# A recommendation tower: the Gram products in eight pieces among other matmuls

## Chip, core and metric

One core of a Trainium2 chip runs the whole kernel. The metric is the device time of one execution in microseconds, the median over several runs. TensorE multiplies, ScalarE and VectorE move results from PSUM to SBUF and split them, GpSimd starts the gathers, SyncE the other transfers.

## The reference

2,048 samples each look up one row of 128 numbers in each of 26 tables. With the dense input these are 27 vectors a sample; all pairs are multiplied, and the products feed a tower of three layers.

```python
e = jnp.stack([tbl_0[ids[:, 0]], ..., tbl_25[ids[:, 25]]], axis=1)
combined = jnp.concatenate([dense_output[:, None, :], embeddings], axis=1)
interactions = jnp.einsum('bfd,bgd->bfg', combined, combined)
z = jnp.concatenate([dense_output, interactions[:, iu, ju]], axis=1)   # pairs above the diagonal
h = jnp.concatenate([z, r_dense_output], axis=1)
h = jnp.maximum(h @ W_top1 + b_top1, 0.0)
h = jnp.maximum(h @ W_top2 + b_top2, 0.0)
y = h @ W_top3
```

## The kernel before

A pass `b` of a loop handles 256 samples (two tiles `i` of 128); there are eight passes. All five engines run loops of their own and meet at semaphores. A wait against a value that depends on `b` costs the engine's sequencer an instruction or two.

Sixteen tables are gathered by GpSimd, 16 indirect transfers a tile in four groups (L286), and TensorE transposes each group (`transposes`, L610). The other ten tables lie in SBUF, each split into two parts, `hi` and `lo`. VectorE builds one-hot matrices from the ids (`make_table`, L456, two halves a table, four buffers), and TensorE multiplies them with the table (`unit(b, u)`, L600): 16 matmuls of 256 columns, 20 for unit 9. ScalarE copies each result to `emb_t` (`take_onehot`), in which each sample then has its 27 vectors as columns.

`gram_products(b, i, u)` (L629) takes 64 samples: 128 matmuls of 128 rows by 32 columns with 26 moving columns, one bank. The Gram of a pass is four such halves, 512 matmuls, which stand together at the end of the pass; they use the PSUM banks 2, 0, 2, 1 (`GRAM_BANK`). ScalarE copies each half to `gram` (`take_gram`).

The rest of the tower runs one pass behind: `turn` (four groups of transposes, L641) and `turn_pairs` (L650 to L658) bring the products into columns, ScalarE and VectorE split them (`pairs_hi`, `pairs_lo`), `first` (L676) is the first layer, 48 matmuls in two parts around unit 9, `relu_hi` and `relu_lo` follow, and `second` (L690), the second layer with 24 matmuls, runs two passes behind, between units 4 and 5. VectorE's `last_layer` (bias, third layer) follows it between two pairs of one-hot tables.

TensorE keeps the order that the loop at L696 writes out, and the order is the same in each pass except for the parts under `If`. Behind the loop the tail (L733 to L740) finishes the last pass: turns, the second layer of pass 6, `turn_pairs`, both layers of pass 7.

Of the kernel before, what the change touches and what calls it, by code (L numbers as in the profile page):

```python
# [68 lines left out]
H2_BANK = 0  # L69
GRAM_BANK = [[2, 0], [2, 1]]  # L70


SPLIT_PRODUCTS = [(0, 0), (1, 0), (0, 1)]

# [15 lines left out]
def build(nc, dense_t, ids, ids_t, tables, w1, w2, b2, w3, y):  # L90
# [7 lines left out]
    with ctx:  # L98
# [30 lines left out]
        y_sb = sb("y_sb", [P, 2 * AHEAD + TILES])  # L129
# [90 lines left out]
        def _(sp):  # L220
# [49 lines left out]
            sp.dma_start(y.rearrange("(p t) o -> p (t o)", t=TILES), y_sb[:, 2 * AHEAD:]).then_inc(y_stored, 16)  # L270
# [39 lines left out]
        def _(act):  # L310
# [28 lines left out]
            def take_gram(b, i, u):  # L339
                act.wait_ge(gram_ready, b * 4 + (2 * i + u + 1))  # L340
                act.activation(gram[:, :, i, u * HALF_QUADS:(u + 1) * HALF_QUADS],  # L341
                               work_ps[GRAM_BANK[i][u]].rearrange("r (q g) -> r g q", g=SPAN)[:, 0:SIDE, :], ACT.Copy)\
                   .then_inc(gram_moved, 1)
# [25 lines left out]
            for u in range(ONE):  # L369
# [3 lines left out]
                if u == 0:  # L373
                    take_slots(0, 0, 0)
                    take_slots(0, 0, 1)
                if u == 1:
                    take_slots(0, 0, 2)
                    take_slots(0, 0, 3)
# [62 lines left out]
        def _(dve):  # L441
# [57 lines left out]
            def last_layer(b):  # L499
# [10 lines left out]
                dve.tensor_copy(y_sb[:, bass.ds(b * 2 + 2 * AHEAD, 2)], y_pair[:, :]).then_inc(y_made, 1)  # L510
# [37 lines left out]
            dve.sem_inc(y_made, 1)  # L548

            with dve.Fori(1, STEPS) as b:  # L550
                make_table(b, 2)
                make_table(b, 3)
# [4 lines left out]
                with dve.If(b > 1):  # L557
                    last_layer(b - 2)
# [15 lines left out]
            last_layer(LAST - 1)  # L574
# [8 lines left out]
        def _(pe):  # L583
# [5 lines left out]
            pe.sem_inc(h1_lo_made, 2 * AHEAD)  # L589
# [23 lines left out]
            def gram_products(b, i, u):  # L613
                if (i, u) == (0, 0):
# [5 lines left out]
                if (i, u) == (0, 1):  # L620
                    pe.wait_ge(h1_lo_made, b * 2 + (2 * AHEAD - 1))
                if (i, u) == (1, 0):
                    pe.wait_ge(gram_moved, b * 4 + 1)
                if (i, u) == (1, 1):
                    pe.wait_ge(h1_lo_made, b * 2 + 2 * AHEAD)
                for q in range(HALF_QUADS):
                    for j in range(SHARE):
                        sample = (u * HALF_QUADS + q) * SHARE + j
                        mm = pe.matmul(work_ps[GRAM_BANK[i][u]][j * SPAN:(j + 1) * SPAN, q * SPAN:q * SPAN + SIDE],  # L629
                                       emb_t[:, i, sample, :], emb_t[:, i, sample, 1:SLOTS], start=True, stop=True)  # L630
                mm.then_inc(gram_ready, 1)

            def turn(b, n):
                if n == 0:
                    pe.wait_ge(gram_moved, b * 4 + 4)
                if n >= WORK:
                    pe.wait_ge(pairs_act, b * len(TURNS_ACT) + (TURNS_ACT.index(n - WORK) + 1 + AHEAD))
                if n in (0, WORK):
# [26 lines left out]
            def first(b, f):  # L665
                whole = [(3, n) for n in (0, 1)] + [(k, n) for k in range(3) for n in (0, 1)]
                halves = [(k, n) for k in range(2) for n in (2, 3)] + [(k, n) for k in (3, 2) for n in (2, 3)]
                order = (whole, halves)[f]
                if f == 0:
                    pe.wait_ge(dense_lo_made, b + 1)  # L670
                    pe.wait_ge(h2_biased, b + 1)
                for k, n in order:
                    if f == 0 and n == 0 and k in (0, 1):
                        pe.wait_ge(pairs_lo_made, b * 2 + (k + 1 + AHEAD))
                    for w, x in SPLIT_PRODUCTS:
                        mm = pe.matmul(h1_out(n), w1_sb[w][:, k, n * P:(n + 1) * P],  # L676
                                       dense_in[:, x, :] if k == 3 else pairs_in[x][:, k, :],
                                       start=(k, n, w, x) == (*order[0], 0, 0),
                                       stop=(k, n, w, x) == (*order[-1], *SPLIT_PRODUCTS[-1]))
                    if f == 1 and (k, n) in ((1, 3), order[-1]):  # L680

                        mm.then_inc(h1_ready, 1)

            def second(b):
                for t in range(2):
                    for k in range(N1):
                        if t == 0 and k % 2 == 0:
                            pe.wait_ge(h1_lo_made, b * 2 + (k // 2 + 1 + 2 * AHEAD))
                        for w, x in SPLIT_PRODUCTS:
                            mm = pe.matmul(work_ps[H2_BANK][:, t * H2:(t + 1) * H2], h1_in[x][k][:, t * P:(t + 1) * P],  # L690
                                           w2_sb[w][:, k, :], start=k == 0 and (w, x) == (0, 0),
                                           stop=k == N1 - 1 and (w, x) == SPLIT_PRODUCTS[-1])
                mm.then_inc(h2_ready, 1)


            with pe.Fori(0, STEPS) as b:  # L696
                unit(b, 0)
# [90 lines left out]
```

## Time and profile before

| | us |
|---|---|
| median of 3 runs | 401.58 |
| lowest, highest | 399.63, 402.4 |
| span of the profiled execution | 402.4 |
| TensorE matmul busy in it | 354.5 (88%) |
| VectorE busy | 244.5 (61%) |
| GpSimd busy | 249.8 (62%) |
| ScalarE busy | 147.5 (37%) |

The span runs from the first to the last instruction of one execution. Busy time of matmuls is modelled at their ends, so starts and their distances are what to read on TensorE. "PE" is a matmul, "PEld" the load of its weights, "<-issue" marks idle time for which the profile has no releaser. L with a number is a line of the kernel before.

### The profile page before, as it was taken

To read this page: it belongs to the slowest core of one execution; us is meant where nothing else is said; L and a number is where in the kernel's file an instruction comes from. 1 tells how busy PE (TensorE), PEld (TensorE's weight loads), DVE (VectorE), ACT (ScalarE), POOL (GpSimd) and SP (SyncE) were. 2 spreads that over 40 slices of the span, in tenths; PEclk is the share of its full clock that TensorE was granted. 3 is DMA by queue.
4 is the path that set the end of the run, shared out by engine and by line. 5 is a ranking of instruction groups with operands and counts; after the bars stand their busy time and mean duration, and the time that the engine had idled before them with its cause. 6 is when DMAs were issued, how large, how long until landed. Compare 5 with 4: busy or idle time off the path is not lost.

```text
span 402.4 us, 15193 instructions
## 1 busy us (share of the span) xinstructions
PE 354.5 (88%) x6472; PEld 333.6 (83%) x6472; DVE 244.5 (61%) x307; ACT 147.5 (37%) x302; POOL 249.8 (62%) x264
## 2 busy tenths in 40 slices
PE   0446875799989999999999999999999998999996
PEld 0446764799979998999979997999889997999885
DVE  1848982289257756479357746578455935776133
ACT  2336341254325233524235233534234322524421
POOL 4855877777777777777776767667675767500000
PEclk9996988699999999999999999999999999999999
DMA  7999543123232232332232333222232322100000
GB/s 192 251 238 271 179 105 97 52 81 104 80 91 80 78 106 67 85 97 78 80 91 75 84 92 90 81 65 81 69 92 71 93 73 65 46 0 0 0 2 1
DMA packets 20606, 36.04 MB, mean 90 GB/s; under 512 B 7698, under 2 KB 9490, under 8 KB 20596
## 3 DMA queue, kind: packets, MB, share of 16 engines
q1 hardware_dynamic: 12260, 18.84, 17.1%
q0 software_dynamic: 8192, 16.79, 15.4%
q10 hardware_dynamic: 144, 0.26, 0.2%
q8 instruction: 7, 0.11, 0.1%
q14 instruction: 3, 0.02, 0.0%
HBM read 35.87 MB, written 0.01 MB: 89 GB/s over the span
## 4 chain that ended last, share of the span: by engine, by line
PE 80%; issue 8%; POOL 5%; DMA 3%; SPq 2%; DVE 1%; ACT 1%; POOLq 0%
PE oh_ps L600 37%; PE work_ps L629 14%; PE work_ps L676 11%; PE tr_ps L610 6%; PE work_ps L690 6%; POOL emb L286 5%; PE work_ps L641 3%; DMA emb_t<-table 2%; SPq L227 1%; PE work_ps L658 1%; PE work_ps L650 1%; DMA emb<-table,ids_sb 1%; PE work_ps L654 1%; DVE h L507 0%; DVE h L503 0%
## 5 line engine op out<-in xcount | busy, mean ns | idle before, releaser
L286 POOL DMA_INDIRECT emb<-table,ids_sb x256 | 249.0, 973 | 98.7 <-issue 84.9
L456 DVE TENSOR_TENSOR onehot<-ids_b,rows_ps 125x1024 fp32r<-125x1024 int32 (+1 forms) x160 | 190.5, 1242 | 33.5 <-PE oh_ps L600 33.0
L600 PE MATMUL oh_ps<-onehot,hi 125*128 125x256 f32 x656 | 174.6, 302 | 15.8 <-DVE onehot L456 13.6
L600 PE MATMUL oh_ps<-onehot,lo 125*128 125x256 f32 x656 | 166.4, 289 | 0.0
L600 PEld LDWEIGHTS oh_ps<-onehot,hi 125*128 125x128 f32 x656 | 129.3, 197 | 21.9 <-DVE onehot L456 15.5
L600 PEld LDWEIGHTS oh_ps<-onehot,lo 125*128 125x128 f32 x656 | 129.5, 197 | 0.0
L320 ACT ACTIVATE emb_t<-oh_ps 128x256 f32<-128x256 f32 x80 | 51.3, 641 | 116.5 <-PE oh_ps L600 114.9
L629 PE MATMUL work_ps<-emb_t 128*32 128x26 f32 x4096 | 57.4, 197 | 12.0 <-issue 5.5
L629 PEld LDWEIGHTS work_ps<-emb_t 128*32 128x32 f32 x4096 | 48.3, 111 | 21.9 <-issue 19.4
L610 PE MATMUL tr_ps<-ident,emb 128*128 128x128 f32 x256 | 35.9, 283 | 14.7 <-DMA emb<-table,ids_sb 10.2
L336 ACT ACTIVATE emb_t<-tr_ps 128x512 f32<-128x512 f32 x64 | 43.6, 752 | 2.2 <-PE tr_ps L610 2.2
L610 PEld LDWEIGHTS tr_ps<-ident,emb 128*128 128x128 f32 x256 | 29.9, 146 | 16.4 <-issue 11.7
L496 DVE SCALAR_TENSOR_TENSOR top_in<-work_ps,top_in 128x512 fp32r<-128x512 f32 x16 | 11.0, 689 | 53.3 <-ACT top_in L363 53.3
L676 PE MATMUL work_ps<-top_in,w_hi 128*128 128x256 f32 x192 | 38.1, 283 | 0.1
L341 ACT ACTIVATE gram<-work_ps 128x416 f32<-128x416 f32 x32 | 16.6, 518 | 51.1 <-PE work_ps L629 51.1
L676 PEld LDWEIGHTS work_ps<-top_in,w_hi 128*128 128x128 f32 x192 | 31.3, 190 | 0.3 <-DVE top_in L490 0.3
L363 ACT ACTIVATE top_in<-work_ps 128x512 fp32r<-128x512 f32 x16 | 9.6, 601 | 47.7 <-PE work_ps L676 47.4
L676 PE MATMUL work_ps<-top_in,w_lo 128*128 128x256 f32 x96 | 27.1, 282 | 0.0
L690 PE MATMUL work_ps<-w_hi,top_in 128*128 128x256 f32 x128 | 24.7, 285 | 1.1 <-ACT pairs L349 0.6
L690 PEld LDWEIGHTS work_ps<-w_hi,top_in 128*128 128x128 f32 x128 | 20.5, 191 | 1.7 <-ACT pairs L349 0.9
L480 DVE COPY pairs<-work_ps 128x40 f32<-128x40 f32 (+4 forms) x40 | 6.6, 216 | 19.5 <-PE work_ps L641 19.5
L676 PEld LDWEIGHTS work_ps<-top_in,w_lo 128*128 128x128 f32 x96 | 18.3, 190 | 0.0
(49 smaller groups left out, 206.1 us busy)
## 6 DMA issues: line engine op xcount, KB each, us to landing
ids_b<-ids_t SPq DMA_DIRECT2D x39, 256.0 KB, 3.3
emb<-table,ids_sb POOLq DMA_INDIRECT x256, 2.5
emb_t<-table SPq DMA_DIRECT2D x7, 448.0 KB
dense_sb<-dense_t SPq DMA_DIRECT2D x8, 128.0 KB
emb<-table SPq DMA_DIRECT2D x2, 448.0 KB
gram<-w SPq DMA_DIRECT2D x1, 768.0 KB, 25.1
pairs<-table SPq DMA_DIRECT2D x1, 560.0 KB
pairs<-w SPq DMA_DIRECT2D x1, 512.0 KB, 3.9
```

What stands on the lines that cost most here:

```text
L286: pool.indirect_dma_start(emb[:, i, s, :], None, tables[t], bass.IndirectOffsetOnAxis(ap=ids_sb[:, i, t:t + 1], axis=0),).then_inc(gathere ...
L320: act.activation(emb_t[:, :, :, FIRST_ONEHOT + u], oh_ps[u % 2][:, 0, :].rearrange("d (t p) -> d t p", t=2), ACT.Copy)\
L336: act.activation(emb_t[:, i, :, 1 + GROUP * g:1 + GROUP * (g + 1)], tr_ps[g % 2][:, :, :].rearrange("d f p -> d p f"), ACT.Copy).then_inc( ...
L341: act.activation(gram[:, :, i, u * HALF_QUADS:(u + 1) * HALF_QUADS], work_ps[GRAM_BANK[i][u]].rearrange("r (q g) -> r g q", g=SPAN)[:, 0:S ...
L456: dve.tensor_tensor(onehot[:, n % ONEHOT_BUFFERS, 0:h, :], ids_b[0:CHUNK_ROWS, u, :].unsqueeze(1).to_broadcast([CHUNK_ROWS, h, PAIR]), row ...
L496: dve.scalar_tensor_tensor(lo_part, work_ps[H1_BANK[f]].rearrange("p (a n) -> p a n", a=2), 0.0, hi_part.bitcast(f32), ALU.max, ALU.subtra ...
L600: mm = pe.matmul(oh_ps[u % 2][:, 0, :], part[:, CHUNK_BASE[u] + chunk, :], onehot[:, (HALVES * u + s) % ONEHOT_BUFFERS, c, :], start=chunk ...
L610: t = pe.transpose(tr_ps[g % 2][:, k, :], emb[:, i, s, :], ident[:, :])
L629: mm = pe.matmul(work_ps[GRAM_BANK[i][u]][j * SPAN:(j + 1) * SPAN, q * SPAN:q * SPAN + SIDE], emb_t[:, i, sample, :], emb_t[:, i, sample, ...
L641: t = pe.transpose(work_ps[TURN_BANK[n]][:, k * P:(k + 1) * P], gram[:, 2 * m:2 * m + 2, :, :].rearrange("f a t q -> f (a t q)"), ident[:, :])
L676: mm = pe.matmul(h1_out(n), w1_sb[w][:, k, n * P:(n + 1) * P], dense_in[:, x, :] if k == 3 else pairs_in[x][:, k, :], start=(k, n, w, x) = ...
L690: mm = pe.matmul(work_ps[H2_BANK][:, t * H2:(t + 1) * H2], h1_in[x][k][:, t * P:(t + 1) * P], w2_sb[w][:, k, :], start=k == 0 and (w, x) = ...
```

## The change

The Gram of a pass is issued in eight pieces of 64 matmuls. Between them stand the four quarters of the first layer of pass b-1, units 0 and 1 of pass b+1, and the two halves of the second layer of pass b-1. So units 0 and 1 of pass 0 stand ahead of the loop, `second` runs one pass behind instead of two, and `last_layer` comes at the end of VectorE's pass. All Gram halves use bank 2; each waits for the copy of the one before. VectorE makes tables 0 to 3 of pass b+1 in pass b. ScalarE's order follows.

```diff
-H2_BANK = 0
-GRAM_BANK = [[2, 0], [2, 1]]
+H2_BANK, GRAM_BANK = 0, 2
+FIRST_STEPS = [(3, 0), (3, 1)] + [(k, n) for k in range(3) for n in (0, 1)]
+FIRST_STEPS += [(k, n) for k in range(2) for n in (2, 3)] + [(k, n) for k in (3, 2) for n in (2, 3)]
...
             with act.Fori(1, STEPS) as b:
                 take_onehot(b, 0)
+                take_onehot(b, 1)
+                put_dense(b)
                 take_slots(b, 0, 0)
                 take_slots(b, 0, 1)
-                take_onehot(b, 1)
+                take_turn(b - 1, 0)
+                take_onehot(b, 2)
                 take_slots(b, 0, 2)
                 take_slots(b, 0, 3)
-                put_dense(b)
-                take_onehot(b, 2)
-                take_turn(b - 1, 0)
...
+                take_onehot(b, 9)
+                take_gram(b, 0, 0)
                 relu_hi(b - 1, 0)
-                take_onehot(b, 9)
+                take_gram(b, 0, 1)
                 relu_hi(b - 1, 1)
                 dense_hi(b)
-                for i in range(2):
-                    for u in range(2):
-                        take_gram(b, i, u)
+                take_gram(b, 1, 0)
+                take_gram(b, 1, 1)
...
+            make_table(1, 2)
+            make_table(1, 3)
             with dve.Fori(1, STEPS) as b:
-                make_table(b, 2)
-                make_table(b, 3)
                 take_turn(b - 1, 1)
                 make_table(b, 4)
                 take_turn(b - 1, 3)
                 make_table(b, 5)
-                with dve.If(b > 1):
-                    last_layer(b - 2)
                 make_table(b, 6)
                 make_table(b, 7)
                 for f in range(2):
                     pairs_lo(b - 1, f)
                 make_table(b, 8)
                 make_table(b, 9)
-                relu_lo(b - 1, 0)
                 with dve.If(b < LAST):
                     make_table(b + 1, 0)
-                relu_lo(b - 1, 1)
+                    make_table(b + 1, 1)
+                for f in range(2):
+                    relu_lo(b - 1, f)
                 dense_lo(b)
                 with dve.If(b < LAST):
-                    make_table(b + 1, 1)
+                    make_table(b + 1, 2)
+                    make_table(b + 1, 3)
+                last_layer(b - 1)
...
-            def gram_products(b, i, u):
+            def gram_products(b, i, u, part):
...
-                if (i, u) == (0, 1):
-                    pe.wait_ge(h1_lo_made, b * 2 + (2 * AHEAD - 1))
-                if (i, u) == (1, 0):
-                    pe.wait_ge(gram_moved, b * 4 + 1)
-                if (i, u) == (1, 1):
-                    pe.wait_ge(h1_lo_made, b * 2 + 2 * AHEAD)
-                for q in range(HALF_QUADS):
+                elif part == 0:
+                    pe.wait_ge(gram_moved, b * 4 + (2 * i + u))
+                for q in range(part * HALF_QUADS // 2, (part + 1) * HALF_QUADS // 2):
...
+            def first_begun(b):
+                pe.wait_ge(dense_lo_made, b + 1)
+                pe.wait_ge(pairs_lo_made, b * 2 + (2 + AHEAD))
...
+            unit(0, 0)
+            unit(0, 1)
             with pe.Fori(0, STEPS) as b:
-                unit(b, 0)
                 transposes(b, 0, 0)
                 transposes(b, 0, 1)
-                unit(b, 1)
-                transposes(b, 0, 2)
-                transposes(b, 0, 3)
-                unit(b, 2)
                 with pe.If(b > 0):
                     turn(b - 1, 0)
                     turn(b - 1, 1)
+                unit(b, 2)
+                transposes(b, 0, 2)
+                transposes(b, 0, 3)
                 unit(b, 3)
                 with pe.If(b > 0):
                     turn(b - 1, 2)
                     turn(b - 1, 3)
                 unit(b, 4)
-                with pe.If(b > 1):
-                    pe.wait_ge(pairs_act, b * len(TURNS_ACT) + AHEAD)
-                    second(b - 2)
                 unit(b, 5)
...
                 transposes(b, 1, 3)
-                with pe.If(b > 0):
-                    first(b - 1, 0)
                 unit(b, 9)
                 with pe.If(b > 0):
-                    first(b - 1, 1)
-                for i in range(2):
-                    for u in range(2):
-                        gram_products(b, i, u)
+                    first_begun(b - 1)
+                    first(b - 1, range(0, 4))
+                gram_products(b, 0, 0, 0)
+                with pe.If(b > 0):
+                    first(b - 1, range(4, 8))
+                gram_products(b, 0, 0, 1)
+                with pe.If(b > 0):
+                    first(b - 1, range(8, 12))
+                gram_products(b, 0, 1, 0)
+                with pe.If(b > 0):
+                    first(b - 1, range(12, 16))
+                gram_products(b, 0, 1, 1)
+                with pe.If(b < LAST):
+                    unit(b + 1, 0)
+                gram_products(b, 1, 0, 0)
+                with pe.If(b < LAST):
+                    unit(b + 1, 1)
+                gram_products(b, 1, 0, 1)
+                with pe.If(b > 0):
+                    second(b - 1, 0)
+                gram_products(b, 1, 1, 0)
+                with pe.If(b > 0):
+                    second(b - 1, 1)
+                gram_products(b, 1, 1, 1)
             for n in range(NT):
                 turn(LAST, n)
-            pe.wait_ge(pairs_act, STEPS * len(TURNS_ACT) + AHEAD)
-            second(LAST - 1)
             turn_pairs(LAST)
-            for f in range(2):
-                first(LAST, f)
-            second(LAST)
+            first_begun(LAST)
+            first(LAST, range(len(FIRST_STEPS)))
+            for t in range(2):
+                second(LAST, t)
```

## Rows read from the trace of the kernel before

**Rows 1.** The page, part 4: the chain that ended last, shares by engine.

```profile
PE 80%; issue 8%; POOL 5%; DMA 3%; SPq 2%; DVE 1%; ACT 1%; POOLq 0%
```

**Rows 2.** Windows of L629: length, PE and PEld busy, clock, DMA share, GB/s.

```profile
sum 48.65, PE 43.84 PEld 36.36; mean PE 7.31 PEld 6.06
...
376.65:381.11 4.46, 4.46 (x512) 4.46 (x512) 1.00 0.00 0
```

**Rows 3.** Windows of L629 again, the beginnings of the bursts of passes 1 and 6.

```profile
109.77:110.43 0.66, 0.66 (x70) 0.66 (x74) 1.00 0.35 99
...
332.05:332.72 0.67, 0.67 (x61) 0.64 (x63) 1.00 0.34 98
```

**Rows 4.** Timeline, weight loads, pass 0: start, length, what, [idle before].

```profile
62.91 1.19 PEld L629 LDWEIGHTS work_ps<-emb_t 128*32 128x32 f32 x99 [1.17 <-issue]
64.28 0.59 PEld L629 LDWEIGHTS work_ps<-emb_t 128*32 128x32 f32 x49 [0.17 <-issue]
66.74 1.12 PEld L629 LDWEIGHTS work_ps<-emb_t 128*32 128x32 f32 x95 [1.87 <-issue]
68.05 0.57 PEld L629 LDWEIGHTS work_ps<-emb_t 128*32 128x32 f32 x32 [0.19 <-issue]
70.84 1.90 PEld L629 LDWEIGHTS work_ps<-emb_t 128*32 128x32 f32 x128 [2.23 <-issue]
74.46 1.73 PEld L629 LDWEIGHTS work_ps<-emb_t 128*32 128x32 f32 x109 [1.71 <-issue]
```

**Rows 5.** DMA queues in 62.9 to 77 us: packets, MB, share.

```profile
q8 instruction: 4, 0.07, 2.1%
```

**Rows 6.** DMA queues in 0 to 62.9 us.

```profile
q8 instruction: 2, 0.03, 0.2%
```

**Rows 7.** DMA queues in 79 to 384.2 us, all of them.

```profile
q0 software_dynamic: 6624, 13.58, 16.4%
q1 hardware_dynamic: 6768, 8.55, 9.6%
q14 instruction: 2, 0.02, 0.0%
```

**Rows 8.** DMA queues in 384.2 to 384.7 us.

```profile
q8 instruction: 1, 0.02, 16.6%
```

**Rows 9.** Timeline, TensorE around the turn of the pairs in pass 3.

```profile
180.64 0.60 PE L650 MATMUL work_ps<-ident,pairs 128*128 128x128 f32 x4
181.17 0.41 PE L654 MATMUL work_ps<-ident,pairs 64*64 64x64 f32 x4
181.51 0.68 PE L658 MATMUL work_ps<-ident,pairs 128*64 128x64 f32 x8
182.12 0.39 PE L600 MATMUL oh_ps<-onehot,hi 125*128 125x256 f32 x1
182.34 0.28 PE L600 MATMUL oh_ps<-onehot,lo 125*128 125x256 f32 x1
```

**Rows 10.** Timeline, weight loads at the end of the loop in pass 3.

```profile
206.85 0.23 PEld L629 LDWEIGHTS work_ps<-emb_t 128*32 128x32 f32 x11 [0.18 <-issue]
207.49 0.19 PEld L600 LDWEIGHTS oh_ps<-onehot,hi 125*128 125x128 f32 x1 [0.41 <-issue]
```

**Rows 11.** Windows of TensorE, unit 6 to first layer: pass 1, sum of passes 2-7.

```profile
93.81:101.33 7.52, 7.52 (x66) 1.00 0.31 96
...
sum 49.67, PE 49.67; mean PE 8.28
```

**Rows 12.** The chain that ended last, from 381 us: start, length, what.

```profile
381.34 0.53 ACT gram L341
...
384.23 3.14 PE work_ps L690 x24
```

**Rows 13.** Windows of TensorE in pass 0: length, PE busy, clock, DMA share, GB/s.

```profile
53.90:57.80 3.90, 1.63 (x14) 1.00 0.30 78
57.90:61.20 3.30, 3.30 (x17) 0.50 0.39 101
```

More of the change, by code:

```diff
@@ L128, in build @@
         y_pair = sb("y_pair", [P, 2])
-        y_sb = sb("y_sb", [P, 2 * AHEAD + TILES])
+        y_sb = sb("y_sb", [P, TILES])
         pairs_in = [top_in[:, 1:4, a, :] for a in range(2)]
@@ L372, in _ @@
                 take_onehot(0, u)
-                if u == 0:
+                if u == 1:
                     take_slots(0, 0, 0)
                     take_slots(0, 0, 1)
-                if u == 1:
+                if u == 2:
                     take_slots(0, 0, 2)
@@ L588, in _ @@
             pe.sem_inc(pairs_lo_made, AHEAD)
-            pe.sem_inc(h1_lo_made, 2 * AHEAD)
+            pe.sem_inc(h1_lo_made, AHEAD)
             pe.sem_inc(pairs_act, AHEAD)
@@ L611, in transposes @@
                 t.then_inc(transposed, 1)
-            def gram_products(b, i, u):
-                if (i, u) == (0, 0):
+            def gram_products(b, i, u, part):
+                if part == 0 and (i, u) == (0, 0):
                     pe.wait_ge(onehot_moved, b * ONE + (ONE + AHEAD))
@@ L619, in gram_products @@
                     pe.wait_ge(pairs_lo_made, b * 2 + (AHEAD - 1))
-                if (i, u) == (0, 1):
-                    pe.wait_ge(h1_lo_made, b * 2 + (2 * AHEAD - 1))
-                if (i, u) == (1, 0):
-                    pe.wait_ge(gram_moved, b * 4 + 1)
-                if (i, u) == (1, 1):
-                    pe.wait_ge(h1_lo_made, b * 2 + 2 * AHEAD)
-                for q in range(HALF_QUADS):
+                elif part == 0:
+                    pe.wait_ge(gram_moved, b * 4 + (2 * i + u))
+                for q in range(part * HALF_QUADS // 2, (part + 1) * HALF_QUADS // 2):
                     for j in range(SHARE):
                         sample = (u * HALF_QUADS + q) * SHARE + j
-                        mm = pe.matmul(work_ps[GRAM_BANK[i][u]][j * SPAN:(j + 1) * SPAN, q * SPAN:q * SPAN + SIDE],
+                        mm = pe.matmul(work_ps[GRAM_BANK][j * SPAN:(j + 1) * SPAN, q * SPAN:q * SPAN + SIDE],
                                        emb_t[:, i, sample, :], emb_t[:, i, sample, 1:SLOTS], start=True, stop=True)
-                mm.then_inc(gram_ready, 1)
+                if part == 1:
+                    mm.then_inc(gram_ready, 1)
             def turn(b, n):
@@ L635, in turn @@
                     pe.wait_ge(gram_moved, b * 4 + 4)
+                if n == 2:
+                    pe.wait_ge(h2_biased, b + 1)
                 if n >= WORK:
                     pe.wait_ge(pairs_act, b * len(TURNS_ACT) + (TURNS_ACT.index(n - WORK) + 1 + AHEAD))
-                if n in (0, WORK):
+                if n != 1:
                     pe.sem_inc(turn_begun, 1)
@@ L663, in h1_out, with first @@
                 return work_ps[H1_BANK[n // 2]][:, (n % 2) * PAIR:(n % 2 + 1) * PAIR]
[L665 to L674, printed above, removed]
+            def first(b, steps):
+                for step in steps:
+                    k, n = FIRST_STEPS[step]
                     for w, x in SPLIT_PRODUCTS:
@@ L677, in first, with second @@
                                        dense_in[:, x, :] if k == 3 else pairs_in[x][:, k, :],
-                                       start=(k, n, w, x) == (*order[0], 0, 0),
-                                       stop=(k, n, w, x) == (*order[-1], *SPLIT_PRODUCTS[-1]))
-                    if f == 1 and (k, n) in ((1, 3), order[-1]):
+                                       start=step in (0, 8) and (w, x) == (0, 0),
+                                       stop=step in (7, 15) and (w, x) == SPLIT_PRODUCTS[-1])
+                    if step in (11, 15):
                         mm.then_inc(h1_ready, 1)
[L684 to L693, printed above, removed]
+            def first_begun(b):
+                pe.wait_ge(dense_lo_made, b + 1)
+                pe.wait_ge(pairs_lo_made, b * 2 + (2 + AHEAD))
+            def second(b, t):
+                for k in range(N1):
+                    if t == 0 and k % 2 == 0:
+                        pe.wait_ge(h1_lo_made, b * 2 + (k // 2 + 1 + AHEAD))
+                    for w, x in SPLIT_PRODUCTS:
+                        mm = pe.matmul(work_ps[H2_BANK][:, t * H2:(t + 1) * H2], h1_in[x][k][:, t * P:(t + 1) * P],
+                                       w2_sb[w][:, k, :], start=k == 0 and (w, x) == (0, 0),
+                                       stop=k == N1 - 1 and (w, x) == SPLIT_PRODUCTS[-1])
+                if t == 1:
+                    mm.then_inc(h2_ready, 1)
+            unit(0, 0)
+            unit(0, 1)
             with pe.Fori(0, STEPS) as b:
-                unit(b, 0)
                 transposes(b, 0, 0)
                 transposes(b, 0, 1)
-                unit(b, 1)
-                transposes(b, 0, 2)
-                transposes(b, 0, 3)
-                unit(b, 2)
                 with pe.If(b > 0):
```

7 lines of the change are left out of this document (3 added, 4 removed).

## The prediction

> **What bounds the kernel now.** I read the chain that ended last first. TensorE holds 80% of the span and "issue", time in which an engine waits for nothing that the profile shows, another 8% [rows 1]. So whatever TensorE's own instruction stream loses is lost to the end, and the other engines count only where they make it wait.
>
> Second, the Gram phase by windows. Six bursts (passes 1 to 6, 512 matmuls each) take 48.65 us, 8.11 each; the burst of pass 7 takes 4.46 [rows 2]. The clock is 1.00 in both, and the last one has no gathers beside it (DMA share 0.00). Between groups of weight loads in a burst stands idle put down to issue, 0.18 us ahead of the last eleven of pass 3 [rows 10]. So some 3.65 us a pass are not matrix work: instructions arrive late while gathers run. The beginning of a burst is better: in the first 0.66 and 0.67 us of passes 1 and 6 stand 70 and 61 matmuls [rows 3]; over the six passes 64 matmuls at the start of a burst take 0.65 us.
>
> Third, pass 0, where the code is met for the first time. The weight loads run 148 (99 and 49), then stop 1.87 us, 127 (95 and 32), stop 2.23, 128, stop 1.71, and 109 to the end [rows 4]. 128 loads with their 128 matmuls are 256 instructions of 64 bytes, 16 KB. In just this stretch the instruction queue q8 moves four packets, 0.07 MB, that is 16 KB each [rows 5]; two came before [rows 6]. From 79 to 384.2 us q8 is not among the queues at all: seven trips round the loop of some 1,690 TensorE instructions (809 matmuls, as many loads, and waits), with nothing reloaded [rows 7]. The next q8 packet comes at 384.2 to 384.7 [rows 8], about 30 instructions behind the loop's end. I read that as pages of 256 instructions, the next one asked for on entering a page and kept. Six loads and the two that a start needs make eight pages resident. And the last 109 loads of pass 0 put the loop's end 218 + 5 = 223 instructions into a page: some 33 before the next boundary.
>
> **The change part by part.** The sum is made against the profiled span, 402.4 us; the median of the three runs is 0.8 lower.
>
> *Gram in pieces of 64.* Each piece has 1.4 to 1.9 us of wide matmuls ahead of it, so it starts with instructions at hand as a burst does now: 8 x 0.65 = 5.2 instead of 8.11, -2.9 a pass, -17.4 in passes 1 to 6. Bounds: 8 x 0.56 (the pace of pass 7 for 64) gives -3.6; no better than now, 0.
>
> *Seams.* How 128x32 and 128x128 matmuls change places is seen only under waits, so I bound it. Nearest rows: four transposes with 0.11 between starts begin at 180.64, the 64x64 ones at 181.17, 0.09 late; four with 0.065 put the next at 181.43, it starts at 181.51; eight more end at 182.03, the one-hot matmul starts at 182.12 and its successor 0.22 after it instead of 0.12 [rows 9]. So entering costs 0.09, leaving 0.09 + 0.10: 0.28 a piece. From above, the seam at the loop's end now takes 0.51 from the last Gram start to the first weight load with its branch and waits [rows 10], and entering at most 0.26: 0.76 a piece. I take 0.28 (the nearer rows: a skip test is one sequencer instruction, which fits into the drain). Seven more pieces: 1.96; less 0.17, since unit 9 and its copy no longer stand right ahead of the Gram; plus 0.2 at three exits which read new wait values (two units, second layer): +2.4 a pass, +14.4 in six.
>
> *VectorE.* `last_layer` moves from among the one-hots to the pass's end. Where it stands now it makes units 6 to 8 late: the stretch from unit 6 to the first layer takes 8.28 in each of passes 2 to 7 (49.67 for six), and 7.52 in pass 1, which has no `last_layer` [rows 11]. -0.76 x 6 = -4.6. Unit 5 then follows unit 4 directly; its second half has about 0.1 us to spare by the same durations, 0 is taken. The tables made early hide under the Gram phase.
>
> *One bank.* A half needs its predecessor's copy, 0.53 of ScalarE [rows 12] and about 0.25 around it. 1.4 us of first layer, a unit or second layer covers it. In pass 7 no unit stands between, so one wait of 0.8 is open; the other seams there (five more pieces at 0.28, less 0.17) give 1.2, so pass 7 costs +2.0.
>
> *Pass 0.* Two bank waits (1.6), six taken skips, and unit 2 of pass 1 reaching ScalarE's weight work some 2 us too early; against that, two units stand in page stops that now idle. Taken as 0, between -3 and +4.
>
> *The end.* The second layer of pass 6 leaves the tail. Its 24 matmuls start at 384.23, the last ends 3.14 later [rows 12], and `turn_pairs` can start 0.17 ahead of that end: -2.97. The first layer of pass 7 now waits for both `pairs_lo` ahead of its dense steps: six matmuls at 0.12 lose their cover, +0.7. Together -2.25.
>
> Without anything else: -17.4 + 14.4 - 4.6 + 2.0 - 2.25 = -7.9, so 394.5 of span, 393.7.
>
> *The loop's place.* Units 0 and 1 of pass 0 stand ahead of the loop: 64 instructions; five more skip tests make it longer. Its end moves from 33 before the boundary to over 30 behind it. Each trip then enters the eighth page, asks for a ninth and jumps back into the first. Nothing in the trace shows a ninth page held beside the first. If there is no place for it, the first is gone at every jump back. Price: in pass 0 a page was usable 4.1 and 3.6 us after the one ahead of it (66.74 to 70.84, 70.84 to 74.46) [rows 4]; I take 3.9, open, as nothing is queued behind a jump. TensorE then idles long enough to lose its clock: after a 3.9 us stretch with 1.63 busy the granted clock was 0.50 (1.2 GHz) for 3.3 us, in which 17 matmuls stand in place of 27 [rows 13]: 1.3. Within the pass each page is asked for again; 256 instructions of pieces and wide work last 4.1 to 4.6 us, so this hides but for 0.3. Together 5.5 x 7 jumps = +38.5. From below 3.4 x 7 = +24 (no clock lost, no page seams); from above two fetches in a row, the unwanted page's first, +66.
>
> By the Trainium skill ("Runtime: NRT & Kernel Launch", Instruction fetch mechanics) TensorE's instruction memory holds 2,048 instructions, refilled in blocks of 256, and a taken branch to a target outside what is held waits for a fetch. By that there are exactly eight pages and the case above decides; the trace agrees on the block and on at least eight, and shows no ninth. By the same page's other sentence, that the memory keeps only two blocks, today's loop would reload at every trip; the trace, without one q8 packet in 305 us, contradicts that.
>
> I take the ninth page as having no place: loads that stopped at just eight resident, and a request on entry that the tail shows. 402.4 - 7.9 + 38.5 = 433.0; less 0.8, 432.
>
> **The rivals.**
> 1. *The loop still fits* (more than eight pages, or the jump comes ahead of the request). For it: nothing evicted yet. Against: 384.2. It gives 393.7, faster by 2%. This is the one on the other side; it decides if no q8 packet comes in steady passes.
> 2. *It fits, and seams cost about half of the bound*, 0.5 a piece: 3.9 a pass x 6 + 3.1 in pass 7 = +26.5 against the savings' -24.3: 404, no change. The change then does not do what it says: instruction time given back at seams. For it: TensorE's ends are modelled, and skip tests follow Gram matmuls that queue little.
> 3. *It fits, and seams cost 0.76*: 5.75 x 6 + 4.4 = +38.9, less 24.3: 416. Against it: three size changes cost under 0.2.
> 4. *One bank as a wait in steady passes*: 0.8 against a cover of 1.4 or more; it would need ScalarE 0.6 late. Given no chance of its own.
>
> **How the numbers follow.** First-page loss 0.62; rival 1 0.18; rival 2 0.10; rival 3 0.10. About 1% is what a measurement here can tell from no change. Faster 0.18, same 0.10, slower 0.72. The likeliest case has a range of its own of 415 to 458: -7.9 with +/-3 for pass 0 and the terms above, and between 24 and 66 for seven jumps, of which the top is thin. The range given must reach to the others until 2 in 10 are out: 394 to 458 takes in rivals 2 and 3 and half of rival 1, and leaves out its lower half and two fetches in a row.
>
> **What would show it.** Packets on q8 in every pass and an idle of 3 to 5 us of issue behind the last Gram piece, ahead of the first transposes, then a stretch at clock 0.50: the first-page loss. No q8 packet between pass 0 and the tail refutes it and my time with it. Gram pieces of 64 at 0.65 each confirm the supply term, at 1.0 refute it. Starts 0.2 apart at an entry and 0.15 plus 0.22 at an exit confirm the seams. Units 6 to 8 without waits on VectorE: the 7.52. `turn_pairs` 2.9 us behind the last Gram matmul: the tail.

## The result, and the profile after

| | before | after |
|---|---|---|
| median of 10 runs, us | 401.38 | 447.91 |
| lowest, highest | 399.63, 402.79 | 439.46, 449.95 |
| ratio, 95% interval | | 1.104 [1.098, 1.109] |
| span of the profiled execution | 402.4 | 446.4 |
| granted clock, mean | | 0.918 |

The ratio and its interval go by the changed kernel's four faster executions (439.5 to 445.1 us, middle 443.3); the other eight, the profiled one among them, took 447.0 to 450.0.

The change makes the kernel 10% slower. The forecast was 432, in a range of 394 to 458. The page of the changed kernel, its engines, the two largest queues with the instruction queue, and the chain of waits by engine, is

```profile
PE 370.2 (83%) x6472; PEld 349.2 (78%) x6472; DVE 245.5 (55%) x307; ACT 147.7 (33%) x302; POOL 251.0 (56%) x264
...
q1 hardware_dynamic: 12260, 18.84, 15.3%
q0 software_dynamic: 8192, 16.79, 14.0%
q8 instruction: 61, 1.00, 1.0%
...
PE 75%; issue 11%; POOL 5%; DMA 3%; DVE 2%; ACT 2%; SPq 2%; DVEq 0%; POOLq 0%; ACTq 0%
```

61 packets on q8 where the kernel before has 7, and "issue" up from 8% to 11% of the chain [rows 1]. Between 79 and 384 us the kernel before moved none [rows 7]. Now a pass reloads nine: the queue in the pass from 178.7 to 229.3 us, and then in the 2 us that begin with the branch at the end of that pass:

```profile
q8 instruction: 9, 0.15, 1.3%
```
```profile
q8 instruction: 2, 0.03, 7.7%
```

Where the branch is, the timeline of the weight loads (pass 3) shows the stop, and the windows of TensorE's stretch behind the stop of pass 2 show what follows it (columns: length, busy time and instructions of PE, PEld, DVE, ACT and POOL, clock, DMA share, GB/s):

```profile
228.49 0.87 PEld L629 LDWEIGHTS work_ps<-emb_t 128*32 128x32 f32 x64
234.11 1.57 PEld L614 LDWEIGHTS tr_ps<-ident,emb 128*128 128x128 f32 x8 [4.74 <-issue]
235.66 1.51 PEld L645 LDWEIGHTS work_ps<-ident,gram 128*128 128x128 f32 x8
```
```profile
183.70:188.00 4.30, 4.29 (x20) 4.30 (x21) 0.57 (x4) 1.88 (x6) 1.21 (x2) 0.50 0.01 4
```

The last Gram piece of a pass is followed by 4.7 us without a weight load, and then eight loads of 128 columns take 1.57 us, for the engine runs at half its clock (0.50, 1.2 GHz). The loop's branch itself lasts 4.35 to 4.93 us in the sequencer's records at the ends of passes 1 to 6, and 0.21 at the end of pass 0; in the kernel before it lasts 0.21 to 0.22 each time. From the last Gram start of a pass to the first transpose it is 4.7 to 5.3 us at those six ends and 0.5 at the free one.

The 44.0 us of the two spans by stretch, marked by the first Gram matmul of passes 1 and 7. In the kernel before these are 109.77 [rows 3] and 376.65 [rows 2]. After, the windows of the Gram's line at these marks are

```profile
110.11:110.71 0.60, 0.60 (x64) 0.60 (x64) 1.00 0.26 68
409.36:409.96 0.60, 0.60 (x64) 0.60 (x64) 1.00 0.00 0
```

- To the mark of pass 1: +0.3, but 36 first-layer matmuls (4.3 us at 0.12) that stood ahead of the mark now stand behind it: +4.6.
- Six passes between the marks: 299.3 against 266.9, 49.9 each against 44.5: +32.4.
- From the mark of pass 7 to the end: 37.0 against 25.75, less the same 4.3: +7.0.

### The profile page after: what moved, and what is told of

Its sections match the earlier page's. It is cut to its first block, busy times and chain, and to the rows that moved or that the text cites. A ratio compares the mean times of both kernels' runs of the same rounds, so it can differ in the third digit from the quotient of the medians.

```text
span 446.4 us, 15209 instructions
## 1 busy us (share of the span) xinstructions
PE 370.2 (83%) x6472; PEld 349.2 (78%) x6472; DVE 245.5 (55%) x307; ACT 147.7 (33%) x302; POOL 251.0 (56%) x264
## 4 chain that ended last, share of the span: by engine, by line
PE 75%; issue 11%; POOL 5%; DMA 3%; DVE 2%; ACT 2%; SPq 2%; DVEq 0%; POOLq 0%; ACTq 0%
PE oh_ps L604 33%; PE work_ps L673 12%; PE work_ps L629 11%; PE tr_ps L614 7%; PE work_ps L690 6%; POOL emb L289 5%; PE work_ps L645 3%; DMA emb_t<-table 2%; SPq L230 1%; PE work_ps L662 1%; PE work_ps L654 1%; DVE onehot L460 1%; DMA emb<-table,ids_sb 1%; PE work_ps L658 1%; ACT gram L344 1%
## 5 line engine op out<-in xcount | busy, mean ns | idle before, releaser
L604 PE MATMUL oh_ps<-onehot,hi 125*128 125x256 f32 x656 | 176.6, 305 | 22.1 <-DVE onehot L460 15.0
L604 PE MATMUL oh_ps<-onehot,lo 125*128 125x256 f32 x656 | 169.7, 294 | 0.0
L604 PEld LDWEIGHTS oh_ps<-onehot,hi 125*128 125x128 f32 x656 | 133.7, 204 | 25.3 <-issue 12.8
L604 PEld LDWEIGHTS oh_ps<-onehot,lo 125*128 125x128 f32 x656 | 133.9, 204 | 0.0
L614 PE MATMUL tr_ps<-ident,emb 128*128 128x128 f32 x256 | 41.3, 312 | 39.6 <-issue 28.8
L614 PEld LDWEIGHTS tr_ps<-ident,emb 128*128 128x128 f32 x256 | 34.2, 162 | 41.1 <-issue 40.0
L629 PE MATMUL work_ps<-emb_t 128*32 128x26 f32 x4096 | 56.5, 196 | 7.1 <-issue 3.4
L629 PEld LDWEIGHTS work_ps<-emb_t 128*32 128x32 f32 x4096 | 46.7, 111 | 18.4 <-issue 5.5
L673 PE MATMUL work_ps<-top_in,w_hi 128*128 128x256 f32 x192 | 41.3, 293 | 0.0
L673 PEld LDWEIGHTS work_ps<-top_in,w_hi 128*128 128x128 f32 x192 | 32.4, 194 | 0.5
L690 PE MATMUL work_ps<-w_hi,top_in 128*128 128x256 f32 x128 | 27.3, 295 | 1.4 <-issue 0.9
L507 DVE TENSOR_TENSOR h<-work_ps,b_sb 128x512 f32<-128x512 f32 x8 | 5.5, 692 | 29.6 <-PE work_ps L690 29.6
L645 PE MATMUL work_ps<-ident,gram 128*128 128x128 f32 x104 | 18.5, 333 | 0.7 <-ACT gram L344 0.7
```

The costliest lines, as they stand in the source:

```text
L604: mm = pe.matmul(oh_ps[u % 2][:, 0, :], part[:, CHUNK_BASE[u] + chunk, :], onehot[:, (HALVES * u + s) % ONEHOT_BUFFERS, c, :], start=chunk ...
L614: t = pe.transpose(tr_ps[g % 2][:, k, :], emb[:, i, s, :], ident[:, :])
L629: mm = pe.matmul(work_ps[GRAM_BANK][j * SPAN:(j + 1) * SPAN, q * SPAN:q * SPAN + SIDE], emb_t[:, i, sample, :], emb_t[:, i, sample, 1:SLOT ...
L645: t = pe.transpose(work_ps[TURN_BANK[n]][:, k * P:(k + 1) * P], gram[:, 2 * m:2 * m + 2, :, :].rearrange("f a t q -> f (a t q)"), ident[:, :])
```

## Experiments

All times are medians; the kernel before ran beside each (401.7 to 402.1 in its runs), and the ratios are to it. The loop's place is tested first, then the seams, then the head of the kernel.

### The code moved by products ahead of the loop

```diff
             pe.wait_ge(consts_made, len(row_i) + 1)
+            for _ in range(N):
+                pe.matmul(work_ps[0][:, 0:8], ident[:, :], ident[:, 0:8], start=True, stop=True)
```

The changed kernel with N = 72:

> The changed kernel with 72 small matmuls (144 instructions) on TensorE ahead of its loop, while TensorE waits for the first table anyway. By the count of instructions the loop's start moves from some 130 instructions into the first page of 256 to some 18 into the second; its end stays in the eighth. Page theory: the loop's pages and the one behind it are eight in all, none is lost, the branch at the loop's end takes about 0.2 us again and no instruction packet moves in steady passes; six jumps at about 6.2 us are saved, so 447.9 - 37 = 411, and 394 to 415 as the range. Rival seams (piece changes and skip tests make the kernel slow): nothing changes, 446 to 450. Rival wait (the transposes behind the jump wait for gathers or a copy): nothing changes either.

453.6 us, ratio 1.128 [1.122, 1.133]. The stop stayed. Its page and its weight loads at the end of a pass:

```profile
q8 instruction: 62, 1.02, 1.0%
```
```profile
238.36 1.57 PEld L616 LDWEIGHTS tr_ps<-ident,emb 128*128 128x128 f32 x8 [4.61 <-issue]
```

The changed kernel with N = 24:

> The same with 24 small matmuls (48 instructions): the start stays in the first page (some 178 into it) and the end in the eighth. It is the control for the small matmuls themselves. Page theory: slow as the changed kernel, 445 to 451, with the long branch at six jumps. If the small matmuls help by warming TensorE or in another way, this run is faster too, near 411.

460.8 us, ratio 1.146 [1.141, 1.151], so above the 445 to 451 that I expected; 71 packets on q8. Here the branch is long at the end of pass 0 too (3.9 us), so seven jumps, and the turn behind it waits a second time:

```profile
88.04 1.57 PEld L616 LDWEIGHTS tr_ps<-ident,emb 128*128 128x128 f32 x8 [4.16 <-issue]
91.25 0.93 PEld L647 LDWEIGHTS work_ps<-ident,gram 128*128 128x128 f32 x5 [1.65 <-issue]
```

The kernel before, N = 24 and N = 8:

> The kernel before, nothing changed but 24 small matmuls (48 instructions) ahead of the loop. Its loop ends some 33 instructions ahead of the eighth page; with 48 more it ends 15 behind the boundary, its start stays in the first page. Page theory: the first page is lost at the jump of every pass but the first, six jumps at 4.4 us plus what the halved clock takes (1 to 2 us each), and page stops inside the long Gram burst (up to 2 us each, four pages a pass, as in pass 0): 401.4 + 33 to + 75, so 434 to 476. Rival seams and rival wait: 401 to 403.

> The kernel before with 8 small matmuls (16 instructions) ahead of the loop: its end stays 17 ahead of the boundary. Page theory: 401 to 403, the same as before. If the small matmuls themselves cost something, it shows here.

N = 24: 439.9 us, ratio 1.096 [1.091, 1.101]. N = 8: 402.5 us, ratio 1.002 [0.999, 1.004]. Sixteen small products more, at a place where TensorE has time to spare, cost 37 us. With N = 24 q8 moves 35 packets, and the weight loads at the ends of passes 1 and 2 are

```profile
115.72 0.24 PEld L631 LDWEIGHTS work_ps<-emb_t 128*32 128x32 f32 x14 [0.18 <-issue]
120.95 0.29 PEld L602 LDWEIGHTS oh_ps<-onehot,hi 125*128 125x128 f32 x1 [4.99 <-issue]
...
167.00 1.93 PEld L631 LDWEIGHTS work_ps<-emb_t 128*32 128x32 f32 x128 [1.57 <-issue]
170.81 0.34 PEld L631 LDWEIGHTS work_ps<-emb_t 128*32 128x32 f32 x17 [1.89 <-issue]
171.49 0.29 PEld L602 LDWEIGHTS oh_ps<-onehot,hi 125*128 125x128 f32 x1 [0.16 <-issue]
```

I had expected six long jumps; every other jump is long: 4.99 us idle behind pass 1, then nine packets with stops inside the Gram (1.57 and 1.89), a free jump behind pass 2, a pass without a packet, and so on. Nothing but the place of the code differs between these two kernels, so the price of the changed kernel's loop does not need its Gram pieces.

The run with N = 72 missed because I had counted a product as two instructions. The traces hold 144 weight loads and 144 matmuls for 72 products: with plain float32 operands a product is two of each. So N = 72 moved the code by 288 instructions, N = 24 by 96, N = 8 by 32. By the count of the forecast (before: end of the loop 33 ahead of the boundary behind page 7) this gives

| kernel | loop starts | loop ends | pages with the one behind the end | long jumps |
|---|---|---|---|---|
| before | page 1 | 33 before page 8 | 8 | none |
| before, N = 8 | page 1 | 1 before page 8 | 8 | none |
| before, N = 24 | page 1 | 63 into page 8 | 9 | passes 1, 3, 5 |
| after | 130 into page 1 | 39 into page 8 | 9 | passes 1 to 6 |
| after, N = 24 | 226 into page 1 | 135 into page 8 | 9 | passes 0 to 6 |
| after, N = 72 | 162 into page 2 | 71 into page 9 | 9 | passes 1 to 6 |

The ends can be checked in the stops of pass 0: behind the last stop of its Gram stand 109 weight loads in the kernel before, 125 with N = 8, 29 with N = 24 and 16 in the changed kernel, two instructions each, and some five more to the branch. The starts rest on the count alone, and a dozen instructions more or less would change no row.

### The changed kernel where its loop fits

```diff
+            for _ in range(42):
+                pe.matmul(work_ps[0][0:8, 0:8], ident[:, 0:8], ident[:, 0:8], start=True, stop=True)
```

> The changed kernel with 42 products of 8x8 float32 ahead of the loop; each is two weight loads and two matmuls in the trace, so 168 instructions and not 84. (The runs with 72 and 24 such products, 128x8, moved the code by 288 and 96, not by 144 and 48: by that count the start of the loop lay 418 and 226 instructions into the code, the end 71 into page 9 and 135 into page 8, and in both the loop and the page behind its end touch nine pages.) With 168 the start lies about 42 into page 2 and the end about 207 into page 8, 49 ahead of the boundary: pages 2 to 9, eight. First-page theory: the branch at the loop's end takes 0.21 us in every pass, q8 moves no packet from pass 1 to the end of pass 7, no stretch at half clock behind a jump, passes about 6.2 us shorter than the changed kernel's 49.9, so 43.7; in all 448 - 37 = 411, up to 415 if the products hold up the first units. Rival (the loop of the changed kernel does not fit wherever it lies): branches of 4 to 5 us and nine packets a pass, 448 to 454.

407.1 us, ratio 1.012 [1.007, 1.017] (expected 411): 40.9 us less than the changed kernel's median and 36.3 less than the middle of its faster executions, with 168 instructions more. The queues from 87 to 388.8 us, all of them, and the weight loads at the end of pass 4:

```profile
q0 software_dynamic: 6432, 13.19, 15.8%
q1 hardware_dynamic: 6768, 8.55, 9.7%
q14 instruction: 2, 0.02, 0.0%
```
```profile
262.29 0.89 PEld L631 LDWEIGHTS work_ps<-emb_t 128*32 128x32 f32 x64
263.60 0.86 PEld L616 LDWEIGHTS tr_ps<-ident,emb 128*128 128x128 f32 x8 [0.42 <-issue]
```

No q8 packet, 0.42 idle in place of 4.74, and the eight loads in 0.86 in place of 1.57. The branch lasts 0.21 every time. This is the result that settles the main term, and the kernel in which the other terms can be read. What 42 products cost by themselves was not measured; eight cost the kernel before nothing clear of the noise (402.5 against 402.0).

### The size of a piece

The same kernel with four pieces of 128 matmuls:

```diff
                 with pe.If(b > 0):
                     first_begun(b - 1)
-                    first(b - 1, range(0, 4))
+                    first(b - 1, range(0, 8))
                 gram_products(b, 0, 0, 0)
-                with pe.If(b > 0):
-                    first(b - 1, range(4, 8))
                 gram_products(b, 0, 0, 1)
...
```

> The kernel of the run before (42 small products ahead of the loop), but the Gram in four pieces of 128 matmuls, between them two quarters of the first layer together, units 0 and 1 together, the second layer whole. The loop gets a few instructions shorter, so it fits if that one fits. In the kernel before, the first 128 of a burst take 1.7 to 1.9 us against 2 x 0.65 for two pieces of 64: supply +2.0 a pass. If a piece costs 0.28 to 0.38 of seams (forecast), four fewer give -1.1 to -1.5: +0.5 to +0.9 a pass, 3 to 5 us slower than with eight pieces. If a seam costs 0.76 a piece: -3.0, so 1.0 a pass and 6 us faster.

401.1 us, ratio 0.997 [0.994, 1.001]: 6 us faster than with eight pieces, where I expected 3 to 5 slower. TensorE in pass 4:

```profile
239.29 1.53 PE L631 MATMUL work_ps<-emb_t 128*32 128x26 f32 x128
240.75 0.39 PE L675 MATMUL work_ps<-top_in,w_hi 128*128 128x256 f32 x1
240.97 0.28 PE L675 MATMUL work_ps<-top_in,w_lo 128*128 128x256 f32 x1
...
243.79 1.90 PE L631 MATMUL work_ps<-emb_t 128*32 128x26 f32 x128
245.75 0.38 PE L606 MATMUL oh_ps<-onehot,hi 125*128 125x256 f32 x1
245.96 0.28 PE L606 MATMUL oh_ps<-onehot,lo 125*128 125x256 f32 x1
```

Over passes 2 to 6, 128 matmuls take 1.61 us from the first to the last start, and 64 in the kernel with eight pieces take 0.72: two pieces of 64 gain 0.18, not 0.5, so 0.7 a pass. A seam is an entry of 0.21 in place of a step of 0.12; an exit of 0.12 to 0.26 (0.12 at 240.75, 0.25 at 245.75), 0.16 in the mean, where a Gram step is 0.01; and a second step of 0.22 in place of 0.12. That is 0.09 + 0.15 + 0.10 = 0.34. Four fewer give -1.4 a pass, with +0.7 of supply -0.7, and the interval from one pass's first Gram matmul to the next is 42.90 against 43.60. The rival (0.76 a seam, 6 us faster) has the time right and the seam wrong: both its terms were too large, 0.76 for 0.34 and 0.5 for 0.18, and their difference hides it. The starts in the rows decide.

### The head of the kernel

In the changed kernel, in the one whose loop fits and in the one with four pieces, TensorE stands idle ahead of unit 2 of pass 1. The rows of the three, in this order:

```profile
82.64 1.04 PE L645 MATMUL work_ps<-ident,gram 128*128 128x128 f32 x8
86.40 0.39 PE L604 MATMUL oh_ps<-onehot,hi 125*128 125x256 f32 x1 [2.73 <-DVE onehot L460]
```
```profile
90.29 0.39 PE L606 MATMUL oh_ps<-onehot,hi 125*128 125x256 f32 x1 [3.00 <-DVE onehot L460]
```
```profile
81.78 1.48 PE L647 MATMUL work_ps<-ident,gram 128*128 128x128 f32 x8
84.99 0.39 PE L606 MATMUL oh_ps<-onehot,hi 125*128 125x256 f32 x1 [1.73 <-DVE onehot L460]
```

The table came last: with four pieces it was done at 84.94, ScalarE's copy of unit 0, which the next expectation names, at 84.30. Both stand behind the same work. VectorE makes tables 2 and 3 of pass 1 behind the low parts of two weights, and these wait for ScalarE's splits, which stand behind the fourth copy of the Gram of pass 0. Before, units 0 and 1 of pass 1 lay in between. The edit, in the kernel with four pieces and in the kernel before:

```diff
             for i in range(2):
                 for u in range(2):
+                    if (i, u) == (1, 0):
+                        act.wait_ge(w1_summed, 1)
+                        act.activation(w1_sb[0][:, 3, :], w1_dense, ACT.Copy).then_inc(w_hi_made, 1)
+                        act.wait_ge(w2_ready, 16)
+                        act.activation(w2_sb[0][:, :, :], w2_raw, ACT.Copy).then_inc(w_hi_made, 1)
                     take_gram(0, i, u)
-            act.wait_ge(w1_summed, 1)
-            act.activation(w1_sb[0][:, 3, :], w1_dense, ACT.Copy).then_inc(w_hi_made, 1)
-            act.wait_ge(w2_ready, 16)
-            act.activation(w2_sb[0][:, :, :], w2_raw, ACT.Copy).then_inc(w_hi_made, 1)
```

> The kernel with four pieces and 42 small products (401.1), and ScalarE's last two weight splits (first layer's dense part, second layer) between its second and third copy of the Gram of pass 0, not behind the fourth. Theory on the head: with units 0 and 1 of pass 1 already computed inside the Gram of pass 0, unit 2 is the first thing of pass 1 that needs the copies of unit 0, and these stand on ScalarE behind the two splits and VectorE's answer to them (in that run TensorE stands 2.0 us ahead of unit 2, 82.99 to 84.99, and unit 2 and the transposes behind it run at half clock). So 2.0 us less, and 1 to 2 more where the clock is kept: 397 to 398, a little faster than the kernel before. Rival (that time is set by the gathers or VectorE's tables 2 and 3 of pass 1): unit 2 starts no earlier, 401.

> The kernel before with the same move of ScalarE's two splits. There units 0 and 1 of pass 1 follow the Gram of pass 0 and cover them (no idle over 0.4 us from 76 to 109 in its trace). Theory on the head: no change, 401 to 402. Rival (the late splits cost the kernel before as much): 398 or less.

With four pieces 397.8 us, ratio 0.987 [0.983, 0.991], the fastest kernel of the study: 1.3% below the kernel before, and 3.3 us less than with the late splits. In the kernel before 401.5, ratio 0.9995 [0.997, 1.002]: nothing, as expected. Unit 2 of the first:

```profile
85.04 1.04 PE L648 MATMUL work_ps<-ident,gram 128*128 128x128 f32 x8
85.84 0.36 PE L607 MATMUL oh_ps<-onehot,hi 125*128 125x256 f32 x1
```

The wait is gone, and it belonged to the new order. The same edit with eight pieces:

> The kernel with eight pieces and 42 small products (407.1), and the same move of ScalarE's two weight splits. In its trace TensorE stands 3.3 us ahead of unit 2 of pass 1 (87.02 to 90.29). Theory on the head: 407.1 - 3.3 = 403.8, one less if the clock is kept. Rival (four pieces gained by something else than seams, and the move only works there): 407.

405.5 us, ratio 1.008 [1.005, 1.011], 1.6 below the 407.1 of eight pieces; the profiled spans say 3.5 (404.4 against 407.9). Unit 2 follows without a wait (87.54), so the mechanism holds with either number of pieces; the medians, from two sets of runs, leave its size between the two.

### Two pieces, and what one bank costs

The kernel with four pieces and early splits, with two pieces of 256, all of the first layer ahead of the first and both units and the second layer between them:

> The kernel with four pieces, 42 small products and the weight splits early (397.8), but the Gram in two pieces of 256 matmuls: all of the first layer, two halves, units 0 and 1 of pass b+1, the whole second layer, two halves. Supply: 256 matmuls at a stretch take 3.8 to 3.9 us in the kernel before, two pieces of 128 take 2 x 1.6, so +0.6 a piece, +1.2 a pass. Seams: in the runs so far a piece costs 0.09 at its entry, 0.0 to 0.14 at its exit and 0.10 behind it; two fewer give -0.5 to -0.7. One bank: the second half of each piece now follows the first directly and waits for its copy, 0.8 (forecast), 1.6 a pass. Sum +2.1 to +2.3 a pass, 12 to 14 in all: 410 to 412. If the bank costs nothing, 402; if the small pieces of before are better in every way (their number alone matters, 0.37 each), 393.

408.5 us, ratio 1.015 [1.010, 1.019], below the 410 to 412 expected; the interval between passes is 44.96 against 42.72, +2.24 a pass. TensorE in pass 4, the four halves:

```profile
244.61 1.70 PE L632 MATMUL work_ps<-emb_t 128*32 128x26 f32 x128
247.52 1.76 PE L632 MATMUL work_ps<-emb_t 128*32 128x26 f32 x128 [1.21 <-ACT gram L344]
256.25 2.12 PE L632 MATMUL work_ps<-emb_t 128*32 128x26 f32 x128
258.98 1.89 PE L632 MATMUL work_ps<-emb_t 128*32 128x26 f32 x128 [0.62 <-ACT gram L344]
```

From the last matmul of one half to the first of the next it is 1.40 and 0.81 us here, and 0.81 to 1.41 over passes 2 to 6, 1.12 in the mean; in pass 7, beside no gathers, it is 0.81 both times. So a bank without cover costs 1.1 in steady passes where I had 0.8, and the supply costs less than expected (the eight stretches of 64 sum to 6.80 us over passes 2 to 6, against 6.15 with four pieces: +0.65, not +1.2), perhaps because instructions catch up in these waits. The sum that I expected for a pass held, +2.24 in +2.1 to +2.3, but with a dearer bank and a cheaper supply: that part is luck.

## Why the prediction was right, and where not

**The loop's place** was the term that decided, and it held. *Eight pages and a request on entry*: the kernel before keeps its loop with one instruction to the boundary and loses it, at every other jump, with 63 behind; the changed one keeps it 49 ahead and loses it 39, 71 and 135 behind. "On entry" is looser than I wrote. Behind the loop's exit the next q8 packet comes after 3.2 us in the kernel before and with N = 8 alike, though the boundary lies 33 and 1 instructions behind the exit, and after 6.8 us in the changed kernel, which enters page 8 ahead of it. What sets the moment of a request stays open; the count of pages does not need it. By the Trainium skill ("Runtime: NRT & Kernel Launch", Instruction fetch mechanics) TensorE holds 2,048 instructions in blocks of 256, and a branch out of what is held waits for a fetch. These runs agree with both: eight blocks, and 4.4 us. The two blocks that the same section of the Trainium skill gives as all that is held are contradicted by every pass of 43 to 45 us without a packet.

*The price* was 5.5 for each of seven jumps, 38.5. It is 6.3 for each of six: 299.3 us between the marks against 261.6 with the loop in pages 2 to 8 (112.90 to 374.50). The stop was sized 3.9 and measured 4.7 to 5.3 less 0.5, 4.4 in the mean; the half clock, sized 1.3, costs 1.3 to 2.7, 2.0 in the mean (from the first transpose behind the jump to the next group of transposes it is 5.1 to 6.4 us in place of 3.7); the page seams almost nothing. The seventh jump, out of pass 0, is free: the eighth page is fetched at 78.7, the jump comes at 81.2, and no ninth is asked for. That the late arrival spares the first page is my reading of the packets (with N = 24 in the kernel before the jumps behind passes 0, 2, 4 and 6 are free in the same way); no run separated it. At the end of the kernel, 3.6 more are lost to pages that come late in pass 7 and to half clock in the first layer. All in all the changed kernel and the one whose loop fits differ by 38.5 in the profiled spans (446.4 against 407.9; the second lost 2.8 more in its head) and by 40.9 in the medians (36.3 by the faster executions), against 38.5 forecast. The mechanism is the one forecast; that the size meets so closely is partly luck, for one jump fewer and a dearer jump offset each other.

**The rest was wrong in sum**: the forecast had 393.7 for the change without the page loss, a gain of 2%; the chip says 407.1, a loss of 1.2%, with the 42 products ahead of the loop. Even with a loop that fits, eight pieces are no gain: the time lies between rival 2 (404) and rival 3 (416). By the same marks, profiled execution against profiled execution (407.9 against 402.4):

| stretch | forecast | measured |
|---|---|---|
| to the mark of pass 1 | 0 (-3 to +4) | +7.4 |
| six passes | -7.6 | -5.3 |
| from the mark of pass 7 | -0.25 | +3.3 |

- *Pass 0 taken as 0* is the step that failed most. I had named unit 2 reaching the weights "2 us too early" and set it off against stops that were to be covered. It waits 3.3 us with eight pieces (87.02 to 90.29), and in the changed kernel as well, 83.41 to 86.40, with half clock behind; 2.7 more are lost ahead of the first Gram matmul of pass 0 (0.8 in the changed kernel). That point moves from run to run: 60.6 to 62.9 us in the kernel before, with N = 8 and with early splits, 62.4 to 66.2 in the five kernels with 42 products; why was not found. The other 1.4 lie in pass 0's Gram phase with its page stops and half clock.
- *The end, -2.97 for the second layer of pass 6.* The mechanism does not exist: each pass's second layer still runs once. It left the stretch behind the last Gram matmul (from the last turn to `turn_pairs` 1.0 us in place of 3.9), but its 24 matmuls now stand in pass 7, ahead of that, for 2.9. A step that moves work ahead of a mark is no saving unless what stands there idles.
- *Pass 7, +2.0*: it is +2.6. From its first Gram matmul to the last it takes 14.3 us (374.50 to 388.77), of which the Gram is 4.5 and 60 wide matmuls are 7.2; five seams and one bank wait take the rest. The dense steps' lost cover is +0.7, as forecast (from the last transpose of `turn_pairs` to the last first-layer matmul 6.9 in place of 6.2). Both together are the 3.3 in the table's last row.
- *Supply, 0.65 for 64.* Early pieces take 0.56, later ones 0.7 to 0.8; eight sum to 5.8 us, against 8.1 for a burst. Gain 2.3 a pass where I had 2.9. In pass 7, beside no gathers, every piece takes 0.56. Windows of the changed kernel's first and second piece in pass 3:

```profile
210.12:210.77 0.65, 0.65 (x64) 0.65 (x64) 1.00 0.00 0
212.40:213.10 0.70, 0.67 (x64) 0.68 (x64) 1.00 0.35 94
```

- *Seams, 0.28.* 0.34: entry and second step as forecast, the exit 0.15 in place of 0.09, dearest ahead of units. The bounds (0.28 to 0.76) held it, near the end that I took. Seven at 0.34 less 0.17 are 2.2 a pass, where the forecast, with 0.2 more at three exits, had 2.4. With -2.3 of supply and -0.76 of VectorE that is -0.9 a pass, as in the table.
- *VectorE, -0.76 a pass*: exact. The stretch from unit 6 to unit 9 (the same 64 matmuls as in [rows 11]) takes 7.51 in every pass of the changed kernel, here pass 4:

```profile
247.82:255.33 7.51, 7.51 (x66) 7.51 (x65) 7.51 (x8) 3.44 (x7) 5.68 (x7) 1.00 0.33 97
```

- *One bank, 0.8 open in pass 7*: right. The seam without a unit takes 0.81 from start to start there (0.61 of it idle, in the row below, from the changed kernel), and in steady passes, where something covers it, nothing. Uncovered in steady passes it costs 1.1.

```profile
417.63 1.77 PE L629 MATMUL work_ps<-emb_t 128*32 128x26 f32 x128 [0.61 <-ACT gram L344]
```

So 13.4 us (407.1 less 393.7) are in the terms that I had taken for small. The page loss, 38.5 in the forecast, is 2.4 more than that by the median and 2.2 less by the faster executions. 432 was short of the one by 16 and of the other by 11.

## What to carry to other kernels

TensorE kept a loop here only while its pages, and the one behind its end, were eight: count its instructions from the trace, know where in a page it starts and ends, and count again when something is put ahead of it or into it, for a few tens of instructions were worth 10% here. Between shapes of matmul each change of place cost about a third of a microsecond, so pieces should be as large as the supply of instructions and the buffers allow; in this kernel, with one bank, four of 128 beat eight of 64 and two of 256. And a gain in each pass is paid for at the ends of the loop: walk through the first pass with the new order and ask of each engine what it still has to do there.

## What the hardware showed that I had not expected

- A product with plain float32 operands is two weight loads and two matmuls (144 and 144 for 72). The kernel's own show the same: the Gram's 64 products for 64 samples are the 128 matmuls of a half, and four in `turn_pairs` are the eight of L658 [rows 9], while the units and layers, whose operands are rounded in advance (`f32r` in the kernel), and the transposes are one of each. So a Gram piece of 64 matmuls is 32 samples, and the miss with N = 72 could have been read off the kernel before.
- A lost page is not lost at every jump. In the kernel before, moved by 96 instructions, the long jumps alternate with free ones, and the passes that reload stop inside the Gram as well. From branch to branch passes 2, 4 and 6, which begin with the long branch and reload, take 54.7 to 55.2 us, and passes 1, 3, 5 and 7, without a packet, 43.0 to 46.9.
- Where the branch comes a microsecond after the boundary and not at once, it lasts 3.5 to 3.9 us instead of 4.35 to 4.93; a page 30 instructions behind the target then costs a second wait of 1.7.
- 64 Gram matmuls take 0.54 to 0.56 us when no gathers run, at the start of a burst or not, and up to 1.2 within a burst beside them. What of the gathers slows the instructions was not tried.
